# A graph-attention kernel on one core: reordered preparation, tiny sums added by VectorE, last bank by ScalarE

## What was changed

In the opening, ScalarE takes both of its tiles of the second half of group 0 (tile 3 was VectorE's) and applies the relu of the first half ahead of keeping the W1 columns and b1. The weighing is cut in two, with the transposes of the first half group between; b2 travels with b1 as a 257th column and is added by VectorE; the filler matmul at L735 is taken out. Both tiles of the first projection stand together. At the end of the preparation TensorE projects tile 2 of group 7 ahead of the matmul with the diagonal, and VectorE copies the first half of group 7 ahead of the maximum. The eight opening matmuls of the main loop, high and low part, run for six banks first and then for banks 4 and 5. In the last chunk VectorE adds the tiny sum to banks 0 to 6 in PSUM, and TensorE to bank 7 alone. The last bank's relu and exponential are both taken by ScalarE from PSUM. (Names of semaphores and of one buffer are left out below.)

```diff
--- before.py
+++ after.py
@@ -46,9 +46,7 @@
 UNITS = GROUPS + 1
-HALF_ACT = ((0,), (2,))
-HALF_DVE = ((1,), (3,))
-WARM = (9, 2, 0, 1)
+WARM = (9, 2)
 A1, A2, A1S, B1 = range(4)
@@ -420,7 +419,7 @@
-                act.wait_ge(wv_ps, 1)
+                act.wait_ge(wv_ps, KC)
                 act.activation(W1x[:, :, F:HW], ps[:, WB, 0:KC * P].rearrange("p (c n) -> p c n", c=KC)[:, :, 0:2], ACT.Copy)\
@@ -433,18 +432,26 @@
                 act.activation(b1x[:, 0:F], ps[:, 5, 0:F], ACT.Copy).then_inc(b1_kept, 1)
+                act.activation(gm[:, 5:6], ps[:, 5, F:F + 1], ACT.Copy).then_inc(b1_kept, 1)
...
-            def normalise(g, hf=1):
-                act.wait_ge(rstd_ready, unit_of(g, hf) + 1)
+            def normalise_one(t, end=True):
+                act.wait_ge(rstd_ready, t // 2 + 1)
+                one = act.activation(xn[:, 0, t, :], x_s[:, t, :], ACT.Identity, scale=rstd[:, t:t + 1], bias=shift[:, t:t + 1])
+                if end:
+                    one.then_inc(xn_act, 1)
+            def normalise(g):
+                act.wait_ge(rstd_ready, unit_of(g) + 1)
                 if g >= XN:
                     act.wait_ge(tp_ready, KC * (unit_of(g - XN) + 1))
-                for t in range(NORM_ACT[g]) if g else HALF_ACT[hf]:
+                for t in range(NORM_ACT[g]):
                     tile = g * GT + t
@@ -496,19 +503,20 @@
             keep_acol()
-            normalise(0, 0)
+            normalise_one(0)
             root(0, 2, GT)
+            relu_half(0)
+            keep_wv()
             keep_b1()
-            keep_wv()
-            relu_half(0)
-            normalise(0, 1)
+            normalise_one(2, end=False)
             root(1)
+            normalise_one(3)
             keep_ba()
-            relu_half(1, (0,))
             normalise(1)
-            relu_half(1, (1,))
+            relu_half(1)
+            relu_T(1, (0,))
             root(2)
-            relu_T(1)
+            relu_T(1, (1,))
             normalise(2)
@@ -620,8 +628,10 @@
                 act.activation(e_end[:, ib, 0:F], ps[:, ib, 0:F], ACT.Exp, scale=rden[:, ib:ib + 1]).then_inc(e_end_ready, 1)
-            act.wait_ge(z_ready, 1)
-            act.activation(e_end[:, BANKS - 1, 0:F], z_end, ACT.Exp).then_inc(e_end_ready, 1)
+            act.wait_ge(rd_end, BANKS)
+            act.activation(q_end, ps[:, BANKS - 1, 0:F], ACT.Relu).then_inc(q_ready, 1)
+            act.activation(e_end[:, BANKS - 1, 0:F], ps[:, BANKS - 1, 0:F], ACT.Exp, scale=rden[:, BANKS - 1:BANKS])\
+                .then_inc(e_end_ready, 1)
@@ -638,7 +648,7 @@
                 pe.wait_ge(row_in, 16)
-                pe.matmul(ps[:, 5, 0:F], ones[0:1, 0:P], v_row[0:1, 2 * F:3 * F], start=True, stop=True).then_inc(b1_ps, 1)
+                pe.matmul(ps[:, 5, 0:F + 1], ones[0:1, 0:P], v_row[0:1, 2 * F:3 * F + 1], start=True, stop=True).then_inc(b1_ps, 1)
@@ -648,29 +658,29 @@
-            def weigh():
+            def weigh(kc):
...
                 pe.wait_ge(WT_kept, 1)
-                for kc in range(KC):
-                    for c in range(KC):
-                        last = pe.matmul(ps[:, WB, kc * P:(kc + 1) * P].rearrange("p (n a) -> p n a", a=2), W1T[:, c, kc * P:(kc + 1) * P],
-                                         acol[:, A2:A1S + 1, c].unsqueeze(1).broadcast_to([P, P // 2, 2]),
-                                         start=c == 0, stop=c == KC - 1)
+                for c in range(KC):
+                    last = pe.matmul(ps[:, WB, kc * P:(kc + 1) * P].rearrange("p (n a) -> p n a", a=2), W1T[:, c, kc * P:(kc + 1) * P],
+                                     acol[:, A2:A1S + 1, c].unsqueeze(1).broadcast_to([P, P // 2, 2]),
+                                     start=c == 0, stop=c == KC - 1)
                 last.then_inc(wv_ps, 1)
...
                 for c in range(KC):
-                    pe.matmul(ps[:, BB, 0:P].rearrange("p (n a) -> p n a", a=2), b1rep[:, c, :],
-                              acol[:, A1:A2 + 1, c].unsqueeze(1).broadcast_to([P, P // 2, 2]), start=c == 0, stop=False)
-                pe.matmul(ps[:, BB, 0:1], ones[0:1, 0:P], v_row[0:1, 3 * F:3 * F + 1], start=False, stop=True).then_inc(ba_ps, 1)
+                    last = pe.matmul(ps[:, BB, 0:P].rearrange("p (n a) -> p n a", a=2), b1rep[:, c, :],
+                                     acol[:, A1:A2 + 1, c].unsqueeze(1).broadcast_to([P, P // 2, 2]), start=c == 0, stop=c == KC - 1)
+                last.then_inc(ba_ps, 1)
...
                 pe.wait_ge(xn_act, hf + 1)
-                pe.wait_ge(xn_dve, hf + 1)
+                if hf == 0:
+                    pe.wait_ge(xn_dve, 1)
                 for kc in range(KC):
@@ -680,7 +690,7 @@
                 pe.wait_ge(xn_act, unit_of(g) + 1)
-                pe.wait_ge(xn_dve, unit_of(g) + 1)
+                pe.wait_ge(xn_dve, g + 1)
                 if NORM_POOL[g]:
@@ -728,16 +738,14 @@
             keep_warm(WARM[1])
-            weigh()
-            keep_warm(WARM[2])
+            weigh(0)
             transposes_half(0)
+            weigh(1)
             weigh_b1()
-            keep_warm(WARM[3])
             pe.wait_ge(w1x_ready, 1)
-            project(0, 0, (0,))
-            pe.wait_ge(b1_kept, 1)
+            project(0, 0)
+            pe.wait_ge(b1_kept, 2)
             transposes_half(1)
-            project(0, 0, (1,))
             pe.wait_ge(ba_kept, 1)
@@ -769,13 +777,14 @@
             last_s()
+            project(7, 1, (0,))
+            pe.wait_ge(diag_ready, 1)
+            pe.matmul(ps[:, GB, 0:P], ones[:, :], diag[:, :], start=True, stop=True).then_inc(g_ps, 1)
             sum_h()
...
             turn_r(1)
-            pe.wait_ge(diag_ready, 1)
-            pe.matmul(ps[:, GB, 0:P], ones[:, :], diag[:, :], start=True, stop=True).then_inc(g_ps, 1)
-            project(7, 1)
+            project(7, 1, (1,))
@@ -788,17 +797,18 @@
                 pe.wait_ge(g_ready, 1)
-                for ib in (0, 1, 6, 7, 2, 3, 4, 5):
-                    if ib == H0:
-                        pe.wait_ge(h_kept, 2 * GROUPS - 1)
-                    if ib == H0 + 2:
-                        pe.wait_ge(h_kept, 2 * GROUPS)
-                    if ib == RB[1]:
-                        pe.wait_ge(r_copied, 2)
-                    pe.matmul(ps[:, ib, 0:HW], w_hi[:, 0, 0, ib * P:(ib + 1) * P], hp_hi[:, 0, :], start=True, stop=False)
-                pe.wait_ge(hp_first, 1)
-                for ib in range(BANKS):
-                    pe.matmul(ps[:, ib, 0:HW], w_hi[:, 0, 0, ib * P:(ib + 1) * P], hp_lo[:, 0, :], start=False, stop=False)
+                for banks in (0, 1, 7, 2, 3, 6), (4, 5):
+                    for ib in banks:
+                        if ib == H0:
+                            pe.wait_ge(h_kept, 2 * GROUPS - 1)
+                        if ib == H0 + 2:
+                            pe.wait_ge(h_kept, 2 * GROUPS)
+                        if ib == RB[1]:
+                            pe.wait_ge(r_copied, 2)
+                        pe.matmul(ps[:, ib, 0:HW], w_hi[:, 0, 0, ib * P:(ib + 1) * P], hp_hi[:, 0, :], start=True, stop=False)
+                    pe.wait_ge(hp_first, 1)
+                    for ib in banks:
+                        pe.matmul(ps[:, ib, 0:HW], w_hi[:, 0, 0, ib * P:(ib + 1) * P], hp_lo[:, 0, :], start=False, stop=False)
@@ -832,12 +842,11 @@
                     pe.wait_ge(hp_ready, m + n - 1)
-                if last_chunk:
-                    pe.wait_ge(prep_done, 1)
                 for ib in range(BANKS):
...
                     col = slice(ib * P, (ib + 1) * P)
-                    if last_chunk:
+                    if last_chunk and ib == BANKS - 1:
+                        pe.wait_ge(prep_done, 1)
                         add_tiny(ib)
@@ -899,11 +908,11 @@
-            def normalise(g, hf=1):
+            def normalise(g):
...
                     dve.wait_ge(tp_ready, KC * (unit_of(g - XN) + 1))
-                for t in range(NORM_ACT[g] + NORM_POOL[g], GT) if g else HALF_DVE[hf]:
+                for t in range(NORM_ACT[g] + NORM_POOL[g], GT) if g else (1,):
                     tile = g * GT + t
@@ -920,8 +929,9 @@
                 dve.wait_ge(ba_kept, 1)
+                dve.wait_ge(b1_kept, 2)
                 link(dve.tensor_tensor(gm[:, 6:7], ba[:, 0:1], ba[:, 1:2], ALU.add))
-                dve.tensor_scalar(gm[:, 3:4], gm[:, 6:7], 1 - SLOPE, None, ALU.mult).then_inc(g3_ready, 1)
+                dve.tensor_scalar(gm[:, 3:4], gm[:, 6:7], gm[:, 5:6], 1 - SLOPE, ALU.add, ALU.mult).then_inc(g3_ready, 1)
@@ -951,11 +961,10 @@
             invert(0, 0)
-            normalise(0, 0)
+            normalise(0)
             statistics(0, 1, (1,))
...
             invert(0, 1)
-            normalise(0, 1)
             statistics(1, 0, (1,))
@@ -963,11 +972,11 @@
             statistics(2, 1)
-            statistics(3, 0)
-            invert(2)
             dve.wait_ge(b1_kept, 1)
...
             keep_h(0, (0,))
+            statistics(3, 0)
+            invert(2)
```

(22 more changed lines are left out.)

## What the kernel has to compute

```python
h = maximum(layernorm(x), 0.0)                     # x: (4096, 256)
g = h @ W1 + b1                                    # (4096, 256)
e = leaky_relu((g @ a1)[:, None] + (g @ a2)[None, :] + b2, 0.2)
attention = softmax(where(adj > 0, e, -1e12), axis=1)   # adj: (4096, 4096)
out = x + elu(attention @ g)
```

## Where the time went without the edit

| | us |
|---|---|
| median of three runs | 422.1 |
| the profiled execution, its own time | 421.79 |
| its span | 419.7 |
| TensorE matmuls busy | 414.4 (99%) |
| VectorE busy | 374.0 (89%) |
| ScalarE busy | 308.7 (74%) |
| share of TensorE in the chain that ended last | 96% |

### One profiled run, no edit

One profiled execution on the slowest core, in us unless ns is written; L12 is line 12 of the kernel. 1 busy time (PEld: TensorE's weight loads), 2 busy tenths in 40 slices (PEclk: granted clock), 3 DMA queues, 4 the chain that ended last, 5 costly groups with the idle time before them and its releaser, 6 DMA issues.

```text
span 419.7 us, 8455 instructions
## 1 busy us (share of the span) xinstructions
PE 414.4 (99%) x3331; PEld 408.0 (97%) x3331; DVE 374.0 (89%) x404; ACT 308.7 (74%) x309; POOL 27.1 (6%) x48
## 2 busy tenths in 40 slices
PE   8999999999999999999999999999999999999996
PEld 7888899999999999999999999999999999999996
DVE  5987999999997599999994799999992999999955
ACT  4799898999973788867664879668574789586622
POOL 1211100000000400000000400000001200000003
PEclk9999999999999999999999999999999999999999
DMA  8950158555567256647388066647477256577302
GB/s 270 392 217 2 40 214 313 199 202 200 203 205 289 94 201 209 225 151 276 133 311 300 5 222 252 221 158 269 139 251 283 79 224 208 194 223 264 114 3 98
DMA packets 22585, 82.40 MB, mean 196 GB/s; under 512 B 1531, under 2 KB 14113, under 8 KB 14242
## 3 DMA queue, kind: packets, MB, share of 16 engines
q1 hardware_dynamic: 22276, 81.81, 55.3%
q10 hardware_dynamic: 286, 0.27, 0.2%
HBM read 77.86 MB, written 4.21 MB: 196 GB/s over the span
## 4 chain that ended last, share of the span: by engine, by line
PE 96%; DVE 2%; DMA 1%; ACT 0%; issue 0%; DVEq 0%; ACTq 0%
PE ps L825 54%; PE ps L827 27%; PE ps L702 5%; PE ps L847 2%; PE ps L848 2%; PE ps L849 2%; PE ps L690 1%; DMA W1x<-W 1%; DVE adj_s L932 1%; DVE h_raw L917 0%; PE ps L631 0%; DVE y L1144 0%; PE ps L801 0%; PE ps L657 0%; PE ps L676 0%; PE ps L782 0%
## 5 line engine op out<-in xcount | busy, mean ns | idle before, releaser
L827 PE MATMUL ps<-hp_lo,w_hi 128*128 (+1 forms) x936 | 226.7, 282 | 0.0
L825 PE MATMUL ps<-hp_hi,w_hi 128*128 (+1 forms) x936 | 226.7, 282 | 0.0
L932 DVE SCALAR_TENSOR_TENSOR adj_s<-R,p,adj_s 128x1024 f32<-128x1024 f32 x128 | 165.4, 1333 | 24.0 <-ACT adj_s L483 23.8
L825 PEld LDWEIGHTS ps<-hp_hi,w_hi 128*128 128x128 f32 x936 | 176.7, 189 | 0.0
L827 PEld LDWEIGHTS ps<-hp_lo,w_hi 128*128 128x128 f32 x936 | 176.7, 189 | 0.0
L491 ACT ACTIVATE w_hi<-adj_s 128x2048 fp32r<-128x2048 f32 x64 | 122.3, 1911 | 37.2 <-DVE adj_s L932 37.0
L942 DVE SCALAR_TENSOR_TENSOR w_lo<-adj_s,w_hi 128x2048 fp32r<-128x2048 f32 x64 | 146.1, 2284 | 0.0
L483 ACT ACTIVATE adj_s<-adj_s 128x2048 f32<-128x2048 int32 x64 | 122.2, 1909 | 27.1 <-DMA adj_s<-adj_t 26.7
L825 PE MATMUL ps<-hp_hi,w_lo 128*128 (+1 forms) x944 | 123.0, 283 | 0.0
L825 PEld LDWEIGHTS ps<-hp_hi,w_lo 128*128 128x128 f32 x944 | 117.2, 189 | 0.0
L702 PE MATMUL ps<-W1x,hnT 128*128 128x258 f32 x128 | 30.3, 381 | 0.0
(11 more groups left out here) (115 smaller groups left out, 185.6 us busy)
## 6 DMA issues: line engine op xcount, KB each, us to landing
adj_s<-adj_t SPq DMA_DIRECT2D x64, 1024.0 KB, 4.9
x_s<-x SPq DMA_DIRECT2D x7, 512.0 KB, 8.1
o_s<-x SPq DMA_DIRECT2D x3, 1024.0 KB, 7.8
out<-o_s SPq DMA_DIRECT2D x6, 512.0 KB, 6.8
R<-r_rows SPq DMA_DIRECT2D x1, 1536.0 KB, 6.6
adj_s<-x SPq DMA_DIRECT2D x1, 1024.0 KB, 5.4
out<-adj_s SPq DMA_DIRECT2D x8, 128.0 KB, 1.7
x_s<-x SPq DMA_DIRECT2D x2, 256.0 KB, 4.1
```

The lines of the kernel that those rows point to most:

```text
L825: last = pe.matmul(acc, block_w, hh, start=fresh, stop=False)
L827: pe.matmul(acc, block_w, hl, start=False, stop=False)
L932: last = dve.scalar_tensor_tensor(sgn, R[:, ds(ic * CW, CW)], p[:, ds(source(r, c) + s, 1)], sgn, ALU.max, ALU.mult)
```

## On the chip

The edit hardly moved the run time (-0.32%).

The changed kernel takes 421.2 us (median of 22 executions, 420.43 to 423.19) where the kernel before takes 422.25 us (22 executions, 421.52 to 424.44). The ratio is 0.9968 with a 95% interval of 0.9955 to 0.9981: a small gain, clear of the measurement's uncertainty, about half of the 2.0 us forecast. Of the 22 executions five took 424.3 us or more before and three took 423.0 or more after the change; the medians of the others are 422.1 and 421.15 us.

What follows compares the result with a forecast made beforehand. TensorE was taken as the bound, busy 414.4 of 419.7 us. Gains of 0.6 (opening), 0.5 (end of preparation), 0.8 (tiny sums) and 0.1 (last bank) sum to 2.0 us, from 422.1 to 420.1 us, range 419.3 to 421.6.

Steps and rivals of the forecast that it cites:

- the class: Whole kernel: within 1% of the time before, chance 0.94; faster or slower by over 1%, 0.03 each.
- Opening: Before the main loop: b2's add (0.31 us) and a filler (0.42 us) leave TensorE, first projection earlier; 0.6 us gained.
- Start of the main loop: End of preparation: six low-part matmuls fill TensorE's 0.6 us wait for VectorE's copy; 0.5 us gained.
- the row of 1.55 us for eight matmuls: Main loop's eight opening matmuls: took 1.55 us where 0.95 is needed, the last two waiting for VectorE's 0.70 us copy.
- the chain to the shift: End of preparation: chain to shift g hardly shorter, since the projection's copy now stands ahead of its maximum.
- Seven tiny-sum matmuls off TensorE: Tail: seven of eight leave TensorE, spaced 0.11 us, and VectorE adds the sums in time it has; 0.8 us gained.
- The last bank: Tail, 1.68 us from reciprocal to last add: product and exponential start together on ScalarE, bank 6 finishes inside; 0.1 us gained.
- The strongest way to a slower kernel: Tail: VectorE needs 1.8 us a bank against TensorE's 1.43, losing 2.6 us over seven banks; kernel 422.7 us.
- The main loop was called untouched: Main loop: the change leaves it as it was, so no gain or loss was counted there.

## Looking back

### Why the prediction was right on the whole and wrong in the tail

The forecast was 420.1 us with a range of 419.3 to 421.6, and no change by more than 1%. The kernel went from 422.25 to 421.2 us: in the range and the class, at half the gain. The main cause of the measured gain is work that left TensorE, which bounds the kernel: seven small matmuls in the last chunk (0.69 us), two pieces of work in the opening (about 0.5 us) and a wait filled at the start of the main loop (0.36 us). The main cause of the shortfall is the work behind the last matmul, which grew from 2.00 to 2.41 us.

- **Opening: 0.6 us was counted, for two pieces of TensorE work taken away and the first projection moved ahead.** With the opening put back alone the kernel took 421.66 us against 421.2, so 0.46 us, though the 95% intervals of the two ratios to the kernel before overlap a little (0.9974 to 1.0002 and 0.9955 to 0.9981); the traces bear the size out. From the start of the weighing of the W1 columns to the transposes of group 1 both profiles with the old order took 4.86 us, and three with the new order 4.24 to 4.37. The picture behind it was incomplete. In every profile of the new opening those transposes start 0.15 us after GpSimd's normalised tile of group 1, so they now wait for other engines, and a late landing of x shows. In the profiled execution of the changed kernel VectorE waited 0.61 us for group 1's first tile, the stretch took 4.97 us, and the profiled pair shows a gain of only 0.17 us. With group 1's statistics and tiles read from data that had landed it was 4.39 us.
- **Start of the main loop: 0.5 us was counted, out of a wait of 0.6 us; it was 0.35 us.** With this part alone put back the sixteen matmuls took 2.34 us instead of 1.99. The kernel's times do not show it: the median was 421.52 us, but with five of 12 executions at 423.4 us or more, and 421.1 without them, where the changed kernel has 421.15 without its three of 22. In the traces the mechanism was right. The wait was mis-sized because the row of 1.55 us for eight matmuls runs to the end of the last one, which itself lasts 0.28 us: seven steps of 0.12 and 0.28 make 1.12 us, so the wait was 0.43 us, not 0.6 (the low parts start 1.39 us behind the high ones, where eight at 0.12 need 0.96). That the chain to the shift would not be shorter was right: 34.57 and 34.56 us.
- **Seven tiny-sum matmuls off TensorE: 0.8 us was counted; it was 0.69 us** (12.27 to 11.58 us for the last two pairs). With the sums back on TensorE it was 12.27 us again, and the kernel took 421.41 us; the medians, 0.2 us apart, are too coarse to confirm the size. What is left runs at 0.121 us a matmul instead of 0.119.
- **The last bank: a gain of 0.1 us was counted; it was a loss of 0.41 us.** The stretch from the last matmul's start to the end of VectorE's last add grew from 2.00 to 2.41 us. This is the step that failed. The prediction noted that bank 6 finishes inside the last bank's work and priced that at nothing. In the new order VectorE adds the sums and takes bank 7's reciprocal before bank 6's maximum, so that maximum starts 0.41 us behind the last matmul instead of 0.11 us ahead of it, and GpSimd's add of bank 6 moves 0.5 us later with it. VectorE's add of bank 7, with both of its tensors in SBUF, then ran under it and took 0.96 us. With GpSimd's add cut to 2 of 256 columns it took 0.48 us, the stretch 1.93 us, 0.07 less than before, and the kernel 420.59 us. So only with GpSimd out of the way is the new tail shorter than the old one, by about the 0.1 us that was counted; what ScalarE's finish gives by itself there was not measured. The Trainium skill, page "SBUF — State Buffer", section "Who interferes with whom", says that a VectorE instruction with two SBUF inputs contends with a GpSimd instruction that reads SBUF; the trace agrees, 0.96 us against 0.48.
- **Neither the adds nor the finish alone can be blamed.** With the last bank finished as before the stretch was 2.45 us, since the seven adds keep VectorE behind; with the sums back on TensorE it was 2.42 us, since the early reciprocal makes VectorE wait 0.47 us ahead of bank 6's maximum. Each suffices. With neither, in the kernel before, it was 2.00 us; a kernel with the adds gone and the reciprocal behind the maximum under ScalarE's finish was not tried.
- **The strongest way to a slower kernel, VectorE falling 0.37 us behind at each bank, did not happen.** Its adds of banks 1 to 6 start at 405.92, 407.37, 408.82, 410.27, 411.73 and 413.18 us, 1.45 us apart, which is TensorE's pace.
- **The main loop was called untouched.** It took 354.65 us in the one profile of the kernel before and 354.69 to 354.79 in seven profiles of kernels with the change or most of it (354.78 in the changed one). One profile is not enough to call this 0.1 us an effect; it stays open.

The profiled pair accounts for 0.7 us, the medians for 1.05. The rest is probably the late landing in the profiled execution of the changed kernel. An estimate from the stretches: without it the transposes of group 1 would have started about 0.6 us earlier (4.37 against 4.97 us), against which W1's transposes started 0.28 us earlier in that execution than in the profiled one before; that leaves some 0.3 us. How often group 1 lands late was not measured: in the seven profiles with group 1's own tiles VectorE waited for it twice, 0.61 us here and 0.28 us with the old opening, where TensorE's own work kept the stretch at 4.86 us.

### What to carry to other kernels

When work is moved off the bounding engine in the last stretch, write down what the receiving engine does between the last result and the store, in its new order, and ask which third engine's work moves with it. A wait is sized from the starts of instructions, not from a grouped row whose duration includes the last one's own. In an opening, measure from the start of work that both orders share, since landings and the pace of the first matmuls move by tenths of a microsecond from one execution to the next; and once TensorE's own queue is shorter, ask which landing or engine it waits for next. Where a kernel has a few executions 2 us above the rest, a median of a dozen moves with their number: five of 12 moved one by 0.4 us here (421.52 against 421.1 us without them).

### What the runs showed of the hardware

VectorE's add of one PSUM tile and one SBUF tile ran at its normal length beside GpSimd's add (0.43 us at 413.18 under GpSimd's 0.73 us at 413.16), while the one with two SBUF tiles took twice its length. Of the two kinds only the second was held. With the sums back on TensorE, where GpSimd's add stands in a row of its own, that add ends at 416.56 us and VectorE's, begun at 415.88, at 416.84. The 0.28 us between are about what VectorE's add takes beyond the 0.17 us of an operation on a single column (0.42 to 0.48 less 0.17, an estimate), as if it had been held until GpSimd's add was over; GpSimd's ends in the trace are rough.

Nearly the same opening ran at very different paces from one execution to the next. The four transposes of W1 took 0.60 to 0.63 us or 1.03 to 1.06 us, and in the profiled execution with the end of the preparation put back (423.44 us) the matmuls of the opening were slow until about 10 us, with the transposes of group 1 at 13.44 us instead of 11.14 to 11.50:

```profile
4.98 1.06 PE L658 MATMUL ps<-ident,W1x 128*128 128x128 f32 x4
...
9.10 1.06 PE L686 MATMUL ps<-ident,xn 128*128 128x128 f32 x4
...
13.44 1.06 PE L700 MATMUL ps<-ident,xn 128*128 128x128 f32 x8
```

The same four transposes of the first half group take 0.60 us elsewhere. The granted clock of that execution reads 1.00, the full level of 2.4 GHz, in this very stretch (us, then busy time by engine, granted clock, DMA share, GB/s):

```profile
9.00:10.00 1.00, 1.00 (x7) 1.00 (x7) 0.67 (x5) 0.23 (x1) 0.00 (x0) 1.00 1.10 347
```

So here the durations tell the pace and that column does not. The Trainium skill, page "TensorE: Matmul & The Clock Gate", section "What's actually happening", states that the ramp at a kernel's start varies from run to run; the runs agree, by 2 us of the transposes' start. That all executions at 423 to 424.4 us are of this kind is likely from the size, but only this one was profiled. The new order does not shield the kernel from it: here the slow stretch passed through to the main loop.
